# The weighted combine of half the token tiles as matmuls with diagonal weights, in an RG-LRU and expert block

## The chip, the cores and the metric

One of the eight cores of a Trainium2 chip. The metric is the device time of one execution in microseconds (us); lower is better. TensorE (PE) does matmuls, VectorE (DVE), ScalarE (ACT) and GpSimd (POOL) elementwise work, SyncE (SP) issues DMAs. ACT and POOL can issue DMAs too. Each engine works through its own queue of instructions in order.

## The reference

2048 tokens of 128 features, as 8 sequences of 256. With `xn = layernorm(x)` the result is `x + attn(xn) + ffn(xn)`.

`attn` runs two gated linear recurrences (forward and backward in time) over `gelu(xn)`, halves the sum of their output projections, adds `xn`, and ends as `gelu(...) @ ld_W + ld_b + xn`.

`ffn` is a mixture of 16 experts with 2 choices a token:

```
probs = sigmoid(xf @ gate_w.T);  top_vals, sel = top_k(probs, 2)
weights = top_vals / (top_vals.sum(-1) + 1e-6)
slot = position of (token, choice) in its expert, up to a capacity of 320, else dropped
out_padded[e] = gelu(padded[e] @ w1[e]) @ w2[e]
out[t] = weights[t, 0] * row(t, 0) + weights[t, 1] * row(t, 1)     # 0 where dropped
```

The last line, summed with x, xn and the `ld` product, is the final combine that the change is about.

## The kernel before, in words

Everything is in float32. Tokens are 16 tiles of 128 (`NT`), with the token in the partition; the attention part works on chunks of four tiles (512 columns, `NC` = 4), with the feature in the partition. There is no scheduler: each engine's program is written out by hand, in its block, and the order of the work is that order, with semaphores (`wait_ge`) between the engines.

First come layernorm, routing (logits, top two, ranks, slots) and the recurrences, to about 62 us. From 24 to 60 us POOL scatters the rows of xn to their expert slots in DRAM (`slot_rows`, L329). Then come the experts, 16 of them in 4 rounds of 4: SP loads rows by pairs of experts, TensorE transposes them (L881), does the first product (L891), ScalarE the gelu (L489), TensorE the second product (L903), VectorE copies the results to `ye` (L698, L699), and POOL scatters them (L344) to `choice_rows` in DRAM, where the row of token t and choice k lies at 2t + k. A pair of experts is 5 scatters; `s_back[0]` and `s_back[1]` count those of the even and the odd pairs. The last ten scatters go out after TensorE is done with the experts.

The end of the kernel, which the change touches:

- TensorE: after the last expert, 16 matmuls (L947) make `gelu(...) @ ld_W` with tokens in the partition, four tiles in each of the PSUM banks 0 to 3 (`LD`). A float32 matmul of this kernel is two records in the trace, so L947 has 32.
- VectorE: `acc`, which holds x + xn since L714, gets the bias row `ldb` (L733) and then the four banks (L737).
- SP: waits for all scatters (L272), then issues six loads of `back` (L274), one for each entry of `PIECES`; `back[:, j, :]` holds both rows of a token, 256 columns. Then it issues an output DMA for each piece as the piece is done (L277), and waits for all of them.
- ScalarE: as a piece lands, it multiplies the second choice's rows by their weights (L515), except for the last piece.
- VectorE: as a piece lands, it adds the first choice's rows times their weights to `acc` (L743, scalar_tensor_tensor, one operation for a tile). The second choice is added by POOL for pieces 1, 2 and 3 (L353), by VectorE for pieces 0 and 4 (L756), and for piece 5 by VectorE with weights and all (L750).

`weight[:, k, j:j+1]` is a column, the weight of each token of tile j for its choice k. `keep_warm(b, n)` (L799) is n bfloat16 matmuls of 512 columns into bank b, whose result nobody reads; the kernel before has 18 of them, all before 20 us. `ident` is the identity matrix.

Of the kernel before, what the change touches and what calls it, by code (L numbers as in the profile page):

```python
# [6 lines left out]
def rglru_moe(nc, x_in, w_att, w_gate, cols_in, ldb_in, w1_in, w2_in, y_out):  # L7
# [11 lines left out]
    ALU = mybir.AluOpType  # L19
    ACT = mybir.ActivationFunctionType  # L20
    AX = mybir.AxisListType

    P = 128
    T = 2048
    SEQ = 256
    NT = T // P
# [4 lines left out]
    GROUPS = [(0, 4), (4, 12), (12, 16)]  # L31


    PIECES = [(0, 2), (2, 6), (6, 9), (9, 12), (12, 14), (14, 16)]
    POOL_PIECES = (1, 2, 3)
    GT = max(end - start for start, end in GROUPS)
    CW = TC * P
    E = 16
# [26 lines left out]
    with ctx:  # L65
        def sb(name, shape, dt=fp32):
            return ctx.enter_context(nc.sbuf_tensor(name, shape, dt))

        def sem(name):
            return ctx.enter_context(nc.semaphore(name))  # L70
# [51 lines left out]
        hid = sb("hid", [P, 2, FB, 3 * P])  # L122
        ye = sb("ye", [P, 2, PT, P])
        back = sb("back", [P, NT, K * P])

        ps = ctx.enter_context(nc.psum_tensor("ps", [P, 8, 512], fp32))

# [55 lines left out]
        s_turn = sem("s_turn")  # L183
        s_back = [sem(f"s_back{r}") for r in range(2)]
        s_res = [sem(f"s_res{n}") for n in range(len(PIECES))]
        s_second = sem("s_second")
        s_acc = [sem(f"s_acc{n}") for n in range(len(PIECES))]
        s_first = sem("s_first")
        s_out = sem("s_out")

        x_ap = x_in.rearrange("p (j d) -> p j d", d=P)
# [3 lines left out]
        def bank(b, n=512):  # L195
            return ps[:, b, 0:n]
# [25 lines left out]
        def _(sp):  # L222
# [47 lines left out]

            for r in range(2):
                sp.wait_ge(s_back[r], 16 * PT * (NP // 2))  # L272
            for n, (start, end) in enumerate(PIECES):
                sp.dma_start(back[:, start:end, :], choice_ap[:, start:end, :]).then_inc(s_res[n], 16)  # L274
            for n, (start, end) in enumerate(PIECES):
                sp.wait_ge(s_acc[n], 1)
                sp.dma_start(out_ap[:, start:end, :], acc[:, start:end, :]).then_inc(s_out, 16)  # L277
            sp.wait_ge(s_out, 16 * len(PIECES))
# [2 lines left out]
        def _(pool):  # L281
# [54 lines left out]
            with pool.Fori(0, NP // 2) as it:  # L336
                for r in range(2):
                    for n in range(PT):


                        if n in (0, 2):
# [2 lines left out]
                        pool.indirect_dma_start(  # L344
                            choice_rows, bass.IndirectOffsetOnAxis(tags[:, r, n:n + 1], 0),
                            ye[:, r, n, :], None, bounds_check=last_id, oob_is_err=False).then_inc(s_back[r], 16)


            for i, n in enumerate(POOL_PIECES):
                start, end = PIECES[n]  # L350
                pool.wait_ge(s_first, i + 1)
                pool.wait_ge(s_second, n + 1)
                nc.gpsimd.tensor_tensor(acc[:, start:end, :], acc[:, start:end, :], back[:, start:end, P:2 * P],  # L353
                                        ALU.add).then_inc(s_acc[n], 1)

        @block.scalar
        def _(act):
# [151 lines left out]


            act.wait_ge(s_weight, 1)
            for n, (start, end) in enumerate(PIECES[:-1]):
                act.wait_ge(s_res[n], 16)
                for j in range(start, end):
                    last = nc.scalar.activation(back[:, j, P:2 * P], back[:, j, P:2 * P], ACT.Copy,  # L515
                                                scale=weight[:, 1, j:j + 1])
                last.then_inc(s_second, 1)

        @block.vector
        def _(dve):  # L520
# [209 lines left out]
            results(it, 3)  # L730


            then_wait(nc.vector.tensor_tensor(acc[:], acc[:], ldb[:].unsqueeze(1).to_broadcast([P, NT, P]), ALU.add))  # L733
            for c in range(NC):
                dve.wait_ge(s_ld_ps, c + 1)
                a = acc[:, c * TC:(c + 1) * TC, :].rearrange("p j d -> p (j d)")
                then_wait(nc.vector.tensor_tensor(a, a, bank(LD[c]), ALU.add))  # L737

            dve.wait_ge(s_weight, 1)
            for n, (start, end) in enumerate(PIECES):  # L740
                dve.wait_ge(s_res[n], 16)
                for j in range(start, end):
                    last = nc.vector.scalar_tensor_tensor(acc[:, j, :], back[:, j, 0:P], weight[:, 0, j:j + 1],  # L743
                                                          acc[:, j, :], ALU.mult, ALU.add)
                if n in POOL_PIECES:
                    last.then_inc(s_first, 1)
                elif n == len(PIECES) - 1:
                    then_wait(last)
                    for j in range(start, end):
                        last = nc.vector.scalar_tensor_tensor(acc[:, j, :], back[:, j, P:2 * P],  # L750
                                                              weight[:, 1, j:j + 1], acc[:, j, :], ALU.mult, ALU.add)
                    last.then_inc(s_acc[n], 1)
                else:
                    then_wait(last)
                    dve.wait_ge(s_second, n + 1)
                    nc.vector.tensor_tensor(acc[:, start:end, :], acc[:, start:end, :], back[:, start:end, P:2 * P],  # L756
                                            ALU.add).then_inc(s_acc[n], 1)

        @block.tensor
        def _(pe):  # L760
# [178 lines left out]
            down(it, 2)  # L939
            down(it, 3)  # L940

            for c in range(NC):
                for i in range(TC):
                    j = c * TC + i
                    last = mm(ps[:, LD[c], i * P:(i + 1) * P], xg_t[:, j * P:(j + 1) * P], watt[:, W_LD, :],  # L947
                              start=True, stop=True, skip_group_check=True)
                last.then_inc(s_ld_ps, 1)


# [29 lines left out]
```

## Time and profile before

| what | us |
|---|---|
| median of 3 runs | 143.61 (143.56 to 144.35) |
| the profiled execution, its own time | 142.94 |
| its span, first to last instruction | 141.1 |
| PE busy | 98.7 (70%) |
| DVE busy | 82.7 (59%) |
| POOL busy | 79.5 (56%) |
| ACT busy | 57.7 (41%) |
| mean granted clock of TensorE | 0.917 of full |

All times in the rows count from the start of the span. "SPq" is SP's queue, where DMAs are issued; the time of such a row is the issue, not the transfer. A row of the timeline that ends in xN merges N instructions; its length runs from the start of the first to the end of the last. In the rows by window, (xN) is the number of instructions. A granted clock of 1.00 is 2.4 GHz and 0.50 is 1.2 GHz.

### The profile page before, as it was taken

The page shows a single profiled execution, that of the slowest core. Times are in us where ns is not written, and L with a number is a line of the kernel's source. Part 1 is how long each engine was busy: PE and PEld are TensorE (multiplying, and loading weights), DVE is VectorE, ACT ScalarE, POOL GpSimd, SP SyncE. Part 2 cuts the span into 40 slices and gives each one's busy share as a digit, 9 for nine tenths or more (in the row PEclk, how much of TensorE's full clock was granted, in tenths as well). Part 3 has the DMA queues.
Part 4 walks back from the last instruction along what each step waited for, and adds up shares of the span by engine and source line. Part 5 has one row for each costly group of instructions (what it writes and reads, how often), then busy time and mean ns, then how long its engine had stood idle before and what let it go on. Part 6 is the DMA issues. An engine that isn't in the chain of part 4 may idle for free.

```text
span 141.1 us, 1801 instructions
## 1 busy us (share of the span) xinstructions
PE 98.7 (70%) x501; PEld 64.0 (45%) x501; DVE 82.7 (59%) x228; ACT 57.7 (41%) x98; POOL 79.5 (56%) x96
## 2 busy tenths in 40 slices
PE   0969999979989566666999999899989930000000
PEld 0247674424324111115988989678687930000000
DVE  3698765894999599937535426062332295006970
ACT  4039699866667855624330330312303000005700
POOL 6111157778777877700067777778777887600720
PEclk9999999999999999999999999999999996555555
DMA  4999981821111111145538366584631101049641
GB/s 107 326 387 280 390 360 57 252 72 59 56 37 56 56 56 46 47 114 124 169 93 249 121 216 212 169 234 156 173 100 46 54 28 49 32 125 348 234 151 35
DMA packets 17911, 20.73 MB, mean 147 GB/s; under 512 B 2254, under 2 KB 14288, under 8 KB 17904
## 3 DMA queue, kind: packets, MB, share of 16 engines
q1 hardware_dynamic: 11104, 11.98, 27.2%
q10 hardware_dynamic: 4496, 4.46, 9.8%
q0 software_dynamic: 2304, 4.21, 9.0%
q8 instruction: 3, 0.05, 0.1%
q14 instruction: 4, 0.03, 0.1%
HBM read 10.65 MB, written 10.52 MB: 150 GB/s over the span
## 4 chain that ended last, share of the span: by engine, by line
POOL 25%; issue 22%; PE 19%; DMA 15%; DVE 13%; POOLq 1%; DVEq 0%; ACT 0%; SPq 0%
POOL slot_rows L329 15%; POOL choice_rows L344 10%; PE ps L903 8%; PE ps L891 6%; DMA choice_rows<-ye,tags 5%; DVE acc L743 4%; DMA back<-choice_rows 3%; DMA x<-x_d 3%; DMA xe<-slot_rows 2%; DMA slot_rows<-rows,slot 2%; PE ps L881 2%; PE ps L767 2%; PE ps L777 1%; DVE stats L541 1%; DVE rows L553 1%
## 5 line engine op out<-in xcount | busy, mean ns | idle before, releaser
L344 POOL DMA_INDIRECT choice_rows<-ye,tags x40 | 39.9, 997 | 23.3 <-DVE ye L699 13.0
L329 POOL DMA_INDIRECT slot_rows<-rows,slot x32 | 31.4, 982 | 12.7 <-issue 12.7
L489 ACT ACTIVATE hid<-ps 128x640 f32<-128x640 f32 x16 | 11.3, 704 | 32.7 <-PE ps L891 32.3
L903 PE MATMUL ps<-w,hid 128*128 128x128 f32 x192 | 22.7, 275 | 0.0
L903 PEld LDWEIGHTS ps<-w,hid 128*128 128x128 f32 x192 | 22.1, 192 | 0.2 <-issue 0.2
L891 PE MATMUL ps<-xe_t,w 128*128 128x320 f32 x64 | 18.9, 438 | 1.5 <-DVE xe_t L711 0.9
L796 PE MATMUL ps<-proj,watt 128*128 128x512 f32 x32 | 14.7, 602 | 1.2 <-DVE gate_x L640 1.1
L891 PEld LDWEIGHTS ps<-xe_t,w 128*128 128x128 f32 x64 | 11.5, 190 | 6.0 <-issue 1.5
L703 DVE COPY tags<-xe 128x5 int32<-128x5 int32 x8 | 1.5, 184 | 20.4 <-SPq L261 20.4
L515 ACT ACTIVATE back<-back,weight 128x128 f32<-128x128 f32 x14 | 4.4, 390 | 20.1 <-DMA back<-choice_rows 20.1
L743 DVE SCALAR_TENSOR_TENSOR acc<-back,weight,acc 128x128 f32<-128x128 f32 x16 | 7.0, 500 | 9.6 <-DMA back<-choice_rows 9.6
L796 PEld LDWEIGHTS ps<-proj,watt 128*128 128x128 f32 x32 | 5.5, 189 | 9.6 <-issue 6.9
L803 PE MATMUL ps<-ones 128*128 128x512 bf16 x18 | 7.4, 546 | 3.2 <-POOL ones L305 3.2
L675 DVE TENSOR_TENSOR_SCAN gate_x<-decay,ps 128x512 f32<-128x512 f32 x8 | 9.3, 1200 | 0.0
L698 DVE COPY ye<-ps 128x256 f32<-128x256 f32 x16 | 6.7, 417 | 3.8 <-PE ps L903 3.8
L858 PE MATMUL ps<-gate_x,watt 128*128 128x512 f32 x8 | 4.5, 644 | 5.8 <-DVE gate_x L675 5.8
L688 DVE COPY xe_t<-ps 128x640 f32<-128x640 f32 x7 | 5.8, 825 | 4.5 <-PE ps L881 3.2
L353 POOL TENSOR_TENSOR acc<-acc,back 128x384 f32<-128x384 f32 (+1 forms) x3 | 3.5, 1155 | 8.6 <-ACT back L515 7.9
L787 PE MATMUL ps<-xg_t,watt 128*128 128x512 f32 x16 | 7.7, 602 | 0.1
L316 POOL COPY rows<-rows 128x512 f32<-128x512 f32 x3 | 1.8, 616 | 9.7 <-DVE rows L553 5.9
L372 ACT ACT_TABLE_LOAD x5 | 6.4, 1283 | 1.3 <-PEq L974 1.2
L439 ACT ACTIVATE ps<-ps,cols 128x512 f32<-128x512 f32 x8 | 5.3, 662 | 3.1 <-PE ps L796 3.1
(94 smaller groups left out, 149.0 us busy)
## 6 DMA issues: line engine op xcount, KB each, us to landing
w<-w_d ACTq DMA_DIRECT2D x16, 256.0 KB, 3.4
slot_rows<-empty_rows SPq DMA_DIRECT2D x1, 2580.0 KB, 12.8
xe<-slot_rows SPq DMA_DIRECT2D x7, 322.5 KB, 3.8
choice_rows<-zeros SPq DMA_DIRECT2D x1, 2048.0 KB, 14.3
x<-x_d SPq DMA_DIRECT2D x3, 256.0 KB, 4.9
back<-choice_rows SPq DMA_DIRECT2D x3, 256.0 KB, 6.2
back<-choice_rows SPq DMA_DIRECT2D x2, 384.0 KB, 5.7
choice_rows<-ye,tags POOLq DMA_INDIRECT x40
```

Of the source, the lines that this page charges most:

```text
L329: pool.indirect_dma_start(slot_rows, bass.IndirectOffsetOnAxis(slot[:, k, j:j + 1], 0), rows[:, j, k, :], None, bounds_check=NSLOT - 1, oo ...
L344: pool.indirect_dma_start(choice_rows, bass.IndirectOffsetOnAxis(tags[:, r, n:n + 1], 0), ye[:, r, n, :], None, bounds_check=last_id, oob_ ...
L372: nc.scalar.activation(unused[:, tables[0]:tables[0] + 1], consts[:, 1:2], func)
L489: nc.scalar.activation(hid[:, o, :, o * HALF:o * HALF + CAP], ps[:, HID[o]:HID[o] + FB, 0:CAP], ACT.Gelu).then_inc(s_gelu, 1)
L675: nc.vector.tensor_tensor_scan(gate_x[:, d, way], decay[:, d, way], ps[:, b + d, there], 0.0, ALU.mult, ALU.add).then_inc(s_h, 1)
L698: nc.vector.tensor_copy(ye[:, r, tiles, :], y_ps[:, full, :])
L743: last = nc.vector.scalar_tensor_tensor(acc[:, j, :], back[:, j, 0:P], weight[:, 0, j:j + 1], acc[:, j, :], ALU.mult, ALU.add)
L787: mm(bank(PROJ[d]), watt[:, W_X + d, :], xg_t[:, chunk(c)], start=True, stop=True).then_inc(s_pj_ps, 1)
L796: mm(bank(GATE[2 * d + n]), watt[:, w + d, :], proj[:, d, chunk(c)], start=True, stop=True).then_inc(s_gate_ps, 1)
L803: mm(bank(b), ones[:], ones[:].unsqueeze(1).to_broadcast([P, 4, P]), start=True, stop=True)
L891: last = mm(ps[:, HID[o] + b, 0:CAP], w1[:, r, o, b * P:(b + 1) * P], xe_t[:, r, o * CAP:(o + 1) * CAP], start=True, stop=True)
L903: last = mm(ps[:, RES[o], n * P:(n + 1) * P], hid[:, o, b, n * P:(n + 1) * P], w2[:, r, o, b, :], start=(b == 0), stop=(b == FB - 1))
```

## The change

`PIECES` becomes eight pieces of two tiles. The even ones are combined by TensorE, the odd ones by VectorE, and POOL has no part in the combine.

- ScalarE, after the experts, builds for each of the 8 tiles of the even pieces and each choice a 128 by 128 matrix `diag` with that weight column on its diagonal, from `ident` (16 operations).
- TensorE waits until VectorE has added `ldb` to `acc`. Bank c then gets an identity matmul that puts `acc` of even piece c into its first half, and the four ld products, two tiles (of even piece c) on top of that and two (of odd piece c) into the second half.
- VectorE adds only the second halves to `acc`.
- TensorE then runs 24 keep-warm matmuls once `s_back[0]` is complete, 8 more once `s_back[1]` is, and for each even piece, as it lands, four products of `diag` with rows of `back` on top of the bank.
- The even pieces are loaded by SP, the odd ones by ScalarE's DMA queue. ScalarE copies each finished even piece from PSUM to `acc` and issues its output; SP issues the outputs of the odd pieces.

```diff
--- before.py
+++ after.py
@@ -31,8 +31,10 @@
     GROUPS = [(0, 4), (4, 12), (12, 16)]
 
 
-    PIECES = [(0, 2), (2, 6), (6, 9), (9, 12), (12, 14), (14, 16)]
-    POOL_PIECES = (1, 2, 3)
+    PIECES = [(j, j + 2) for j in range(0, 16, 2)]
+    PE_PIECES = (0, 2, 4, 6)
+    DVE_PIECES = (1, 3, 5, 7)
+    PW = 2
     GT = max(end - start for start, end in GROUPS)
     CW = TC * P
     E = 16
@@ -122,6 +124,7 @@
         hid = sb("hid", [P, 2, FB, 3 * P])
         ye = sb("ye", [P, 2, PT, P])
         back = sb("back", [P, NT, K * P])
+        diag = sb("diag", [P, len(PE_PIECES), PW, K, P])
 
         ps = ctx.enter_context(nc.psum_tensor("ps", [P, 8, 512], fp32))
 
@@ -183,9 +186,11 @@
         s_turn = sem("s_turn")
         s_back = [sem(f"s_back{r}") for r in range(2)]
         s_res = [sem(f"s_res{n}") for n in range(len(PIECES))]
-        s_second = sem("s_second")
+        s_base = sem("s_base")
+        s_ld_added = sem("s_ld_added")
+        s_diag = sem("s_diag")
+        s_sum = sem("s_sum")
         s_acc = [sem(f"s_acc{n}") for n in range(len(PIECES))]
-        s_first = sem("s_first")
         s_out = sem("s_out")
 
         x_ap = x_in.rearrange("p (j d) -> p j d", d=P)
@@ -270,9 +275,11 @@
 
             for r in range(2):
                 sp.wait_ge(s_back[r], 16 * PT * (NP // 2))
-            for n, (start, end) in enumerate(PIECES):
+            for n in PE_PIECES:
+                start, end = PIECES[n]
                 sp.dma_start(back[:, start:end, :], choice_ap[:, start:end, :]).then_inc(s_res[n], 16)
-            for n, (start, end) in enumerate(PIECES):
+            for n in DVE_PIECES:
+                start, end = PIECES[n]
                 sp.wait_ge(s_acc[n], 1)
                 sp.dma_start(out_ap[:, start:end, :], acc[:, start:end, :]).then_inc(s_out, 16)
             sp.wait_ge(s_out, 16 * len(PIECES))
@@ -344,14 +351,6 @@
                         pool.indirect_dma_start(
                             choice_rows, bass.IndirectOffsetOnAxis(tags[:, r, n:n + 1], 0),
                             ye[:, r, n, :], None, bounds_check=last_id, oob_is_err=False).then_inc(s_back[r], 16)
-
-
-            for i, n in enumerate(POOL_PIECES):
-                start, end = PIECES[n]
-                pool.wait_ge(s_first, i + 1)
-                pool.wait_ge(s_second, n + 1)
-                nc.gpsimd.tensor_tensor(acc[:, start:end, :], acc[:, start:end, :], back[:, start:end, P:2 * P],
-                                        ALU.add).then_inc(s_acc[n], 1)
 
         @block.scalar
         def _(act):
@@ -509,12 +508,26 @@
 
 
             act.wait_ge(s_weight, 1)
-            for n, (start, end) in enumerate(PIECES[:-1]):
-                act.wait_ge(s_res[n], 16)
+            for m, n in enumerate(PE_PIECES):
+                start, end = PIECES[n]
                 for j in range(start, end):
-                    last = nc.scalar.activation(back[:, j, P:2 * P], back[:, j, P:2 * P], ACT.Copy,
-                                                scale=weight[:, 1, j:j + 1])
-                last.then_inc(s_second, 1)
+                    for k in range(K):
+                        last = nc.scalar.activation(diag[:, m, j - start, k, :], ident[:], ACT.Copy,
+                                                    scale=weight[:, k, j:j + 1])
+                last.then_inc(s_diag, 1)
+            for r in range(2):
+                act.wait_ge(s_back[r], 16 * PT * (NP // 2))
+            for n in DVE_PIECES:
+                start, end = PIECES[n]
+                act.dma_start(back[:, start:end, :], choice_ap[:, start:end, :]).then_inc(s_res[n], 16)
+
+            for m, n in enumerate(PE_PIECES):
+                start, end = PIECES[n]
+                act.wait_ge(s_sum, m + 1)
+                nc.scalar.copy(acc[:, start:end, :].rearrange("p j d -> p (j d)"),
+                               bank(LD[m], PW * P)).then_inc(s_acc[n], 1)
+                act.wait_ge(s_acc[n], 1)
+                act.dma_start(out_ap[:, start:end, :], acc[:, start:end, :]).then_inc(s_out, 16)
 
         @block.vector
         def _(dve):
@@ -730,31 +743,28 @@
             results(it, 3)
 
 
-            then_wait(nc.vector.tensor_tensor(acc[:], acc[:], ldb[:].unsqueeze(1).to_broadcast([P, NT, P]), ALU.add))
-            for c in range(NC):
+            nc.vector.tensor_tensor(acc[:], acc[:], ldb[:].unsqueeze(1).to_broadcast([P, NT, P]),
+                                    ALU.add).then_inc(s_base, 1)
+            dve.wait_ge(s_base, 1)
+            for c, n in enumerate(DVE_PIECES):
+                start, end = PIECES[n]
                 dve.wait_ge(s_ld_ps, c + 1)
-                a = acc[:, c * TC:(c + 1) * TC, :].rearrange("p j d -> p (j d)")
-                then_wait(nc.vector.tensor_tensor(a, a, bank(LD[c]), ALU.add))
+                a = acc[:, start:end, :].rearrange("p j d -> p (j d)")
+                nc.vector.tensor_tensor(a, a, ps[:, LD[c], PW * P:2 * PW * P], ALU.add).then_inc(s_ld_added, 1)
 
             dve.wait_ge(s_weight, 1)
-            for n, (start, end) in enumerate(PIECES):
+            for c, n in enumerate(DVE_PIECES):
+                start, end = PIECES[n]
+                dve.wait_ge(s_ld_added, c + 1)
                 dve.wait_ge(s_res[n], 16)
                 for j in range(start, end):
                     last = nc.vector.scalar_tensor_tensor(acc[:, j, :], back[:, j, 0:P], weight[:, 0, j:j + 1],
                                                           acc[:, j, :], ALU.mult, ALU.add)
-                if n in POOL_PIECES:
-                    last.then_inc(s_first, 1)
-                elif n == len(PIECES) - 1:
-                    then_wait(last)
-                    for j in range(start, end):
-                        last = nc.vector.scalar_tensor_tensor(acc[:, j, :], back[:, j, P:2 * P],
-                                                              weight[:, 1, j:j + 1], acc[:, j, :], ALU.mult, ALU.add)
-                    last.then_inc(s_acc[n], 1)
-                else:
-                    then_wait(last)
-                    dve.wait_ge(s_second, n + 1)
-                    nc.vector.tensor_tensor(acc[:, start:end, :], acc[:, start:end, :], back[:, start:end, P:2 * P],
-                                            ALU.add).then_inc(s_acc[n], 1)
+                then_wait(last)
+                for j in range(start, end):
+                    last = nc.vector.scalar_tensor_tensor(acc[:, j, :], back[:, j, P:2 * P], weight[:, 1, j:j + 1],
+                                                          acc[:, j, :], ALU.mult, ALU.add)
+                last.then_inc(s_acc[n], 1)
 
         @block.tensor
         def _(pe):
@@ -939,14 +949,33 @@
             down(it, 2)
             down(it, 3)
 
-
-
-            for c in range(NC):
+            pe.wait_ge(s_base, 1)
+            for c, n in enumerate(PE_PIECES):
+                start, end = PIECES[n]
+                mm(ps[:, LD[c], 0:PW * P], ident[:], acc[:, start:end, :].rearrange("p j d -> p (j d)"),
+                   start=True, stop=False, skip_group_check=True)
                 for i in range(TC):
                     j = c * TC + i
                     last = mm(ps[:, LD[c], i * P:(i + 1) * P], xg_t[:, j * P:(j + 1) * P], watt[:, W_LD, :],
-                              start=True, stop=True, skip_group_check=True)
+                              start=False, stop=(i >= PW), skip_group_check=True)
                 last.then_inc(s_ld_ps, 1)
+
+            pe.wait_ge(s_gelu, 4 * (NP // 2) + 2)
+            pe.wait_ge(s_back[0], 16 * PT * (NP // 2))
+            keep_warm(HID[1] + 1, 24)
+            pe.wait_ge(s_back[1], 16 * PT * (NP // 2))
+            keep_warm(HID[1] + 1, 8)
+            for m, n in enumerate(PE_PIECES):
+                start, end = PIECES[n]
+                pe.wait_ge(s_diag, m + 1)
+                pe.wait_ge(s_ld_added, m + 1)
+                pe.wait_ge(s_res[n], 16)
+                for j in range(start, end):
+                    to = ps[:, LD[m], (j - start) * P:(j - start + 1) * P]
+                    for k in range(K):
+                        last = mm(to, diag[:, m, j - start, k, :], back[:, j, k * P:(k + 1) * P],
+                                  start=False, stop=(k == K - 1), skip_group_check=True)
+                last.then_inc(s_sum, 1)
 
 
 def kernel(**inputs):
```

## Rows read from the trace of the kernel before

**Rows 1.** The chain of waits from 95 us: start, us, what.

```profile
121.88 2.17 DMA choice_rows<-ye,tags
...
124.55 4.73 DMA back<-choice_rows
...
136.45 0.26 DVEq L65
```

**Rows 2.** Per microsecond: us, busy of each engine, PEclk, DMA share, GB/s.

```profile
125.00:126.00 1.00, 0.00 (x0) 0.00 (x0) 0.00 (x0) 0.00 (x0) 0.00 (x0) 0.50 0.60 143
...
130.00:131.00 1.00, 0.00 (x0) 0.00 (x0) 1.00 (x5) 1.00 (x5) 0.26 (x1) 0.50 1.08 360
```

**Rows 3.** Timeline of SP: start, us, engine, line, operation.

```profile
124.13 3.45 SPq L274 DMA_DIRECT2D back<-choice_rows  x6
...
126.67 0.91 SPq L274 DMA_DIRECT2D back<-choice_rows  x1
```

**Rows 4.** DMA issues: count, KB each, us from issue to landing.

```profile
back<-choice_rows SPq DMA_DIRECT2D x3, 256.0 KB, 6.2
...
out_d<-acc SPq DMA_DIRECT2D x3, 128.0 KB, 2.0
```

**Rows 5.** Timeline of all engines, the end.

```profile
132.37 1.04 POOL L353 TENSOR_TENSOR acc<-acc,back 128x384 f32<-128x384 f32 x1 [0.23 <-DVE acc L743]
...
135.45 0.61 DVE L743 SCALAR_TENSOR_TENSOR acc<-back,weight,acc 128x128 f32<-128x128 f32 x2
...
136.10 0.61 DVE L750 SCALAR_TENSOR_TENSOR acc<-back,weight,acc 128x128 f32<-128x128 f32 x2
...
136.74 0.33 SPq L277 DMA_DIRECT2D out_d<-acc  x1
```

**Rows 6.** Timeline of VectorE, two short stretches.

```profile
129.31 1.44 DVE L743 SCALAR_TENSOR_TENSOR acc<-back,weight,acc 128x128 f32<-128x128 f32 x5 [1.02 <-DMA back<-choice_rows]
...
132.47 1.08 DVE L743 SCALAR_TENSOR_TENSOR acc<-back,weight,acc 128x128 f32<-128x128 f32 x1
```

**Rows 7.** Timeline of all engines, from the last expert.

```profile
108.03 0.71 ACT L489 ACTIVATE hid<-ps 128x640 f32<-128x640 f32 x1 [0.37 <-PE ps L891]
...
110.51 3.74 PE L947 MATMUL ps<-watt,xg_t 128*128 128x128 f32 x32
...
114.50 1.97 POOL L344 DMA_INDIRECT choice_rows<-ye,tags  x1 [0.30 <-issue]
...
115.66 2.85 DVE L737 TENSOR_TENSOR acc<-acc,ps 128x512 f32<-128x512 f32 x4
```

**Rows 8.** Granted clock (PEclk) in two windows of 0.2 us.

```profile
117.40:117.60 0.20, 0.00 (x0) 0.00 (x0) 0.20 (x1) 0.00 (x0) 0.20 (x1) 1.00 0.00 0
...
117.60:117.80 0.20, 0.00 (x0) 0.00 (x0) 0.19 (x1) 0.00 (x0) 0.15 (x1) 0.50 0.00 0
```

**Rows 9.** Groups by line and form: count, busy us, mean ns, idle before.

```profile
L384 ACT COPY xn_t<-ps 128x512 f32<-128x512 f32 x4 | 2.1, 593 | 2.5 <-PE ps L767 2.5
...
L515 ACT ACTIVATE back<-back,weight 128x128 f32<-128x128 f32 x14 | 4.4, 390 | 20.1 <-DMA back<-choice_rows 20.1
...
L947 PE MATMUL ps<-watt,xg_t 128*128 128x128 f32 x32 | 3.7, 275 | 0.0
```

**Rows 10.** Timeline of TensorE, the start.

```profile
9.69 1.86 PE L777 MATMUL ps<-wgate,xn_t 128*128 128x16 f32 x8 [0.77 <-ACT xn_t L384]
...
11.39 1.87 PE L803 MATMUL ps<-ones 128*128 128x512 bf16 x4
...
14.87 0.47 PE L767 MATMUL ps<-ident,rows 128*128 128x128 f32 x1
...
15.61 0.60 PE L767 MATMUL ps<-ident,rows 128*128 128x128 f32 x4
...
17.28 0.59 PE L803 MATMUL ps<-ones 128*128 128x512 bf16 x2
...
18.52 0.38 PE L803 MATMUL ps<-ones 128*128 128x512 bf16 x1
```

## The prediction, made before the changed kernel was run

> **What bounds the kernel now.** I read the chain of waits first, from its end. The kernel ends with a fixed order of things: the last scatter of expert rows is issued by POOL and landed at 124.05, SP then issues the loads of `back`, the chain follows a load of `back` until 129.31, and from there to 136.71 it is VectorE's [rows 1]. So two limits follow each other in the last 17 us: until 124.05 the scatters, which the change leaves alone; from then on a transfer of 2 MB, and the combine that runs behind it.
>
> How far behind? The per-microsecond view shows the 16 DMA engines at a share of 0.60 in the first microsecond and over 1 later, at 360 GB/s [rows 2]. The last of the six loads is issued at 126.67 [rows 3]; loads of its size took 6.2 us in the median of three, so it landed at about 132.9 [rows 4]. The last combine ends at 136.71 [rows 5], so VectorE trails the transfer by 3.8 us. Why it trails is in its own rows: five scalar_tensor_tensor took 1.44 us together while POOL was idle (0.27 us apart), but a single one took 1.08 us, and it lies under POOL's add from 132.37 [rows 5, 6]. There are three such adds, each with an operation stretched beside it. The end is: last output issued at 136.74, 0.03 us behind VectorE [rows 5], landed 2.0 us later [rows 4], span over at 141.1. From the last issue to the end are 4.4 us, and I keep them.
>
> **The change, part by part.**
>
> Up to 110.5 nothing changes. ScalarE is done with the experts at 108.74 [rows 7]; it now builds 16 diagonal tiles, at 0.39 us each [rows 9] 6.2 us, to about 115.0. It has nothing else before the loads land (the first at about 127), so this costs nothing. If that cover were gone it would be 6.2 us.
>
> *The ld matmuls move behind VectorE.* They started at 110.51; now TensorE waits for `s_base`, the end of the add of ldb, behind which the adds out of PSUM start at 115.66 [rows 7]. A gap of 5.1 us. The 32 records of before took 3.74 us, 0.117 each [rows 7]. Each of four banks now has those 8 (0.94 us) and an identity matmul over 256 columns, two records of at most twice 0.117: 0.47. So 1.4 us a bank, 5.6 in all at the full clock, 11.2 at the half.
>
> Which clock? In the trace the last matmul ended at 114.25 and the granted clock fell to 0.50, the lower level of 1.2 GHz, at 117.6, 3.4 us later [rows 7, 8]. The new gap is longer, so I take it to have fallen. How soon it comes back has one place to be read: the start of the kernel. TensorE worked with no gap from 9.69; four 512-column matmuls at 11.39 took 1.87 us, where at full pace they would take 1.01 (0.38 for one, and 0.59 less 0.38, or 0.21, for each further one); a transpose at 14.87 still took 0.47, and four from 15.61 took 0.60 together [rows 10]. So half pace until about 15.1, 5.4 us after the work began without gap. With 5.4 us here, half of that time is lost: the ld matmuls end at 115.65 + 5.6 + 2.7 = 123.95. Bounds: 121.25 if the clock never fell, 126.85 if all of it runs at half.
>
> *Keep-warm matmuls.* 24 wait for the first set of scatters, the last of which POOL issues from 114.50 to 116.47 [rows 7], so that it is over by about 119, and 8 for the second, landed at 124.05; neither holds them. 32 by 0.21 are 6.8 us: to 130.8 (128.1 with no fall). They stand in TensorE's queue ahead of the first sum, whose data I expect at about 128. This is the new wait, and it costs up to 2.7 us at the first piece.
>
> *VectorE's base add* of four halves of a bank: a whole bank takes 0.69 us [rows 7], so under 0.5 us each, behind each bank of TensorE's. It ends at about 124.4, and nothing needs it before 127.
>
> *Loads on two queues.* SP issues four of 256 KB, ScalarE four. Issuing took 3.45 us on SP alone [rows 3] and would take some 1.8 on each. But the bytes are the same and the engines are full from the second microsecond on [rows 2]; what can be won is part of the 0.4 missing in the first one. I take the last landing at 132.8; ends 132.5 and 134.3 (the second if the smaller pieces and the two queues cost each other a quarter of the 6 us of transfer). The Trainium skill has a rule that speaks against this part ("DMA: Bandwidth & Descriptors", section "Issuing engines are not separate DMA queues"): DMAs started from several engines run on the same 16 engines and interleave, and only the sequencer's time of issue is saved. By it the last landing stays where it was, 0.1 us later than my value, and the trace agrees with its ground, a full set of engines under one queue.
>
> *VectorE's half.* Four pieces of two tiles, each four operations. The present last piece is just that pattern: from 135.45 to 136.71, 1.26 us [rows 5]. POOL has no adds any more, so the stretched operations go and it keeps up with the landings: last piece 132.8 + 0.05 + 1.26 = 134.1.
>
> *TensorE's half.* Two tiles by two diagonals by two records: 8 by 0.117 = 0.94 us a piece, 3.75 for four without gaps, and 0.16 for the last to drain (0.275 for one less 0.117) [rows 9]. From 130.8 that ends at 134.7, which is later than the landing would allow (132.8 + 0.05 + 0.94 + 0.16 = 133.95). Then ScalarE copies 256 columns out of PSUM: between 0.39 for 128 and 0.59 for 512 [rows 9], by columns 0.46. So 134.7 + 0.05 + 0.46 = 135.2, and its DMA issue at 135.22. ScalarE's own chain for a piece (copy, wait, 0.35 of issue) is 0.9 us, under the 0.94 of TensorE, so it doesn't bound.
>
> **The sum.** Last output issued at 135.22 instead of 136.74: 1.5 us less, TensorE's chain ending last, VectorE 1.1 us ahead of it. The profiled execution took 142.94 us with a span of 141.1; I expect a span of 139.6 and 141.4 for that execution. The median of the runs shown is 143.61, so 142.1 us.
>
> **Rivals.**
>
> *A: the end follows the last landing.* The clock doesn't fall in the gap, or is back early. For it: only 1.7 us lie between the expected fall (110.57 + 3.4) and the restart. Against it: the fall 3.4 us after the last matmul. Then TensorE is ready at 128.1, its last sum ends at 133.95, the issue is at 134.5: 2.25 us less, 141.3 us.
>
> *B: the loads land later, and there is no gain worth measuring.* Each piece shares the engines with one of the other queue, and early outputs get between the loads. With a last landing at 134.3 the sum ends at 135.45, issue 136.0: 0.75 less, 142.9 us. For it: pieces of four tiles are cut in two and outputs now go out on both queues. Against it: the outputs wait behind the loads of their own queue, and the bytes and the rate are as before.
>
> *C: slower, through the clock.* If TensorE stays at half for R us after 115.65, its chain ends at 115.65 + 5.6 + 6.8 + 3.75 + 0.16 + R/2, that is 132.0 + R/2, and the issue at 132.5 + R/2. It meets the old 136.74 at R = 8.4. At R = 12 the issue is at 138.5: 1.8 us more, 145.4 us; with the half clock to the very end (11.2 of ld, 13.4 of keep-warm, 7.5 of sums) some 155. For it: at the start of the kernel TensorE had done matmuls already before 9.69, so that the 5.4 us may be only the last part of what the clock took. Against it: here nothing interrupts TensorE, from the ld matmuls to the last keep-warm one.
>
> **Numbers.** Forecast 0.44 (own range 141.6 to 142.7), A 0.27, B 0.20, C 0.09. A measurement of this kernel can tell about 1%, 1.4 us, from no change: the line is at 142.2. A lies under it, and a little over half of the forecast: faster 0.53. The rest of the forecast and B are within 1%: 0.38. Slower 0.09. The range that leaves out no more than 2 in 10 goes from 140.9 (A with a landing at 132.5) to 143.6 (B, and C up to its point of decision).
>
> **What would show it.** In the profile after: the granted clock at 0.50 when the ld matmuls start, back within 4 to 7 us, and their end at about 124; the keep-warm block ending at 130 to 131, behind the first landing at about 128; TensorE's sums 0.94 us a piece with no wait for a DMA; all scalar_tensor_tensor near 0.35 us; ScalarE's last copy about 1 us behind VectorE's last operation; DMA engines full from 126 to 132. It is wrong if the sums wait for a landing (A), if the last landing is past 133.5 (B), if the sums' records are 0.23 us apart (C), or if the scatters end at another time than 124.

## The result, and the profile after

The changed kernel takes 140.06 us (median of 4 runs, 139.41 to 142.52) against 143.94 for the kernel before (4 runs): a ratio of 0.9715, 95% interval 0.9658 to 0.9772, so 2.9% faster. The forecast was 142.1 with a range of 140.9 to 143.6. The direction was right; the gain is more than twice the 1.5 us forecast, and the time lies outside the range. One of the four runs of the changed kernel (142.52 us), like the profiled executions of b_pool_one, a_fine and a_fine_warm below, was more than 1.5% above the fastest of its kernel; the ratios leave such runs out. The profiled execution took 139.86 us with a span of 138.1.

The chain of waits after the change, at its end (start, us, what), against [rows 1]:

```profile
126.79 7.07 DMA back<-choice_rows
...
133.99 1.14 PE ps L976 x8
...
135.16 0.37 ACT acc L527
```

It follows a load to 133.85, then one sum of TensorE and one copy of ScalarE. No keep-warm matmul is in it. The timeline of all engines:

```profile
109.55 0.70 ACT L488 ACTIVATE hid<-ps 128x640 f32<-128x640 f32 x1 [0.37 <-PE ps L901]
...
113.16 2.36 DVE L746 TENSOR_TENSOR acc<-acc,ldb 128x2048 f32<-128x2048 f32 x1
...
115.57 1.22 PE L955 MATMUL ps<-acc,ident 128*128 128x256 f32 x2 [3.38 <-DVE acc L746]
...
121.68 1.05 PE L959 MATMUL ps<-watt,xg_t 128*128 128x128 f32 x8
...
122.57 7.07 PE L813 MATMUL ps<-ones 128*128 128x512 bf16 x32
...
125.35 1.91 SPq L280 DMA_DIRECT2D back<-choice_rows  x4
...
125.35 2.03 ACTq L522 DMA_DIRECT2D back<-choice_rows  x4
...
129.48 2.28 PE L976 MATMUL ps<-back,diag 128*128 128x128 f32 x16
...
133.99 1.13 PE L976 MATMUL ps<-back,diag 128*128 128x128 f32 x8 [0.54 <-DMA back<-choice_rows]
...
134.77 0.61 DVE L765 SCALAR_TENSOR_TENSOR acc<-back,weight,acc 128x128 f32<-128x128 f32 x2
...
135.16 0.37 ACT L527 COPY acc<-ps 128x256 f32<-128x256 f32 x1 [1.29 <-PE ps L976]
...
135.56 0.34 ACTq L530 DMA_DIRECT2D out_d<-acc  x1
```

The experts end later than in the profile before, but VectorE's add of `ldb` ends at 115.52 (115.62 before), and TensorE starts there. The ld matmuls end at 122.73, the keep-warm block at 129.64; the first sum starts at 129.48, while the last keep-warm matmul drains. The later sums wait for a landing: the last one starts at 133.99, behind an idle time of 0.54 us that a load ended. VectorE's last operation ends at 135.38, ScalarE's copy at 135.53, and the last output is issued at 135.56. TensorE's clock and the DMA engines per microsecond (the last three columns are granted clock, DMA share and GB/s), against [rows 2, 8]:

```profile
115.00:116.00 1.00, 0.43 (x1) 0.43 (x2) 0.52 (x1) 0.00 (x0) 1.00 (x1) 0.75 0.00 0
...
116.00:117.00 1.00, 1.00 (x4) 0.82 (x4) 0.00 (x0) 0.00 (x0) 0.69 (x2) 0.50 0.08 29
...
118.00:119.00 1.00, 1.00 (x5) 0.91 (x4) 0.39 (x1) 0.00 (x0) 0.94 (x1) 0.55 0.16 50
...
119.00:120.00 1.00, 1.00 (x10) 0.97 (x10) 0.03 (x1) 0.00 (x0) 0.76 (x1) 1.00 0.19 66
...
126.00:127.00 1.00, 1.00 (x6) 0.49 (x5) 0.00 (x0) 0.00 (x0) 0.00 (x0) 1.00 0.42 91
...
130.00:131.00 1.00, 0.91 (x8) 0.74 (x8) 0.87 (x3) 0.37 (x1) 0.00 (x0) 1.00 1.09 350
```

The clock fell to 0.50 at the end of the gap, at about 115.5, and was back at 118.9, 3.3 us after TensorE had started again. The DMA engines fill about as before: counted from the first load issue, their share is 0.72 in the second microsecond and 0.96 in the third, against 0.73 and 1.05. (The row shown with 0.42 starts 0.65 us behind the issue, the one with 0.60 in [rows 2] 0.87 us behind it.) They are then full at 350 GB/s. By line and form, against [rows 6, 9]:

```profile
L976 PE MATMUL ps<-back,diag 128*128 128x128 f32 x32 | 4.4, 282 | 1.2 <-DMA back<-choice_rows 1.1
...
L761 DVE SCALAR_TENSOR_TENSOR acc<-back,weight,acc 128x128 f32<-128x128 f32 x8 | 2.5, 349 | 7.1 <-DMA back<-choice_rows 7.1
```

VectorE's scalar_tensor_tensor all take 0.35 us now. The issues (count, KB, us to landing), against [rows 3, 4]:

```profile
back<-choice_rows SPq DMA_DIRECT2D x4, 256.0 KB, 5.3
...
back<-choice_rows ACTq DMA_DIRECT2D x4, 256.0 KB, 5.7
...
out_d<-acc ACTq DMA_DIRECT2D x4, 128.0 KB, 2.2
```

**Where the time went.** Two stretches tell it, measured from the first load issue, since what lies ahead of it was not changed:

| kernel | first load issue | last output issue | between | span | behind the last issue |
|---|---|---|---|---|---|
| before | 124.13 | 136.74 | 12.61 | 141.1 | 4.4 |
| after | 125.35 | 135.56 | 10.21 | 138.1 | 2.5 |

The first stretch is 2.4 us shorter; I had it 1.5 shorter. The second, which I had kept at 4.4 us, is 1.8 shorter. The loads start 1.2 us later in the profile after; 1.05 of that are there when the first result is scattered (72.15 against 71.10), in code that is the same. The profile of before is an execution 1.0 us under the median of its kernel, and that of b_no_pool below, with the same code up to there, issues its first load at 127.14. So this is variation from execution to execution, and the comparisons below start at the first load issue.

So the first question was what stood behind the last output issue in the kernel before. The view of SP's waits names TensorE, which had been idle since 114.25:

```profile
SPq L65 <- PEq L65: 2.3, 1, 2.3
```

The instructions at the end of the program, of the kernel before (name, count, ns, start), say otherwise. Each engine that reaches the end of its program runs a DRAIN, and all meet in an EVENT_SEMAPHORE:

```profile
L65 PEldq DRAIN  x1: 2200/2200/2200, 112.1 to 112.1; - x1
...
L65 POOLq DRAIN  x1: 7050/7050/7050, 133.9 to 133.9; - x1
...
L65 DVEq DRAIN  x1: 651/651/651, 136.1 to 136.1; - x1
...
L65 SPq DRAIN  x1: 13/13/13, 138.8 to 138.8; - x1
...
L65 SPq EVENT_SEMAPHORE  x1: 17/17/17, 141.1 to 141.1; - x1
```

SP is through at 138.8. POOL's DRAIN is entered with its last add at 133.89 and ends at 140.9, 6.0 us after that add has ended (134.92); the engines meet at 141.1. TensorE's is long over. After the change POOL has nothing to do behind its scatters:

```profile
L67 POOLq DRAIN  x1: 14860/14860/14860, 115.2 to 115.2; - x1
...
L67 PEldq DRAIN  x1: 1113/1113/1113, 134.1 to 134.1; - x1
...
L67 SPq DRAIN  x1: 13/13/13, 137.8 to 137.8; - x1
...
L67 SPq EVENT_SEMAPHORE  x1: 17/17/17, 138.0 to 138.0; - x1
```

Its DRAIN ends at about 130.0 (115.2 + 14.9), 6.0 us after the end of the last scatter issue (124.07), and the engines meet 0.2 us after SP. This became theory 1: the kernel before ended 6.0 us after POOL's last instruction, and not with its last output. The rival, theory 2, was the reading that the waits suggest: TensorE, idle and at the half clock, holds up the end.

### The profile page after: what moved, and what is told of

Read it like the earlier page. It is cut to its first block, busy times and chain, and to the rows that moved or that the text cites. A ratio compares the mean times of both kernels' runs of the same rounds, so it can differ in the third digit from the quotient of the medians.

```text
span 138.1 us, 1948 instructions
## 1 busy us (share of the span) xinstructions
PE 115.3 (83%) x573; PEld 74.9 (54%) x573; DVE 78.4 (57%) x224; ACT 59.5 (43%) x104; POOL 76.8 (56%) x93
## 4 chain that ended last, share of the span: by engine, by line
PE 29%; DVE 26%; issue 16%; DMA 14%; POOL 10%; POOLq 2%; SPq 1%; ACT 1%; DVEq 0%
POOL choice_rows L351 10%; DVE gate_x L688 6%; PE ps L913 6%; DMA choice_rows<-ye,tags 6%; DMA back<-choice_rows 5%; PE ps L901 5%; PE ps L797 4%; PE ps L787 3%; DVE gate_x L653 3%; DMA x<-x_d 3%; PE ps L806 3%; DVE decay L656 2%; DVE norm L660 2%; POOLq L67 2%; PE ps L777 2%
## 5 line engine op out<-in xcount | busy, mean ns | idle before, releaser
L813 PE MATMUL ps<-ones 128*128 128x512 bf16 x50 | 15.0, 449 | 3.2 <-POOL ones L312 3.2
L901 PEld LDWEIGHTS ps<-xe_t,w 128*128 128x128 f32 x64 | 11.6, 190 | 6.4 <-DVE xe_t L701 1.5
L813 PEld LDWEIGHTS ps<-ones 128*128 128x128 bf16 x50 | 5.8, 121 | 9.0 <-POOL ones L312 3.2
L527 ACT COPY acc<-ps 128x256 f32<-128x256 f32 x4 | 1.5, 372 | 19.1 <-PE ps L976 19.1
L797 PE MATMUL ps<-xg_t,watt 128*128 128x512 f32 x16 | 8.9, 692 | 0.0
L392 ACT ACTIVATE proj<-ps,cols 128x512 f32<-128x512 f32 x8 | 5.4, 684 | 3.6 <-PE ps L797 3.5
```

The lines of the kernel that those rows point to most:

```text
L797: mm(bank(PROJ[d]), watt[:, W_X + d, :], xg_t[:, chunk(c)], start=True, stop=True).then_inc(s_pj_ps, 1)
L813: mm(bank(b), ones[:], ones[:].unsqueeze(1).to_broadcast([P, 4, P]), start=True, stop=True)
L901: last = mm(ps[:, HID[o] + b, 0:CAP], w1[:, r, o, b * P:(b + 1) * P], xe_t[:, r, o * CAP:(o + 1) * CAP], start=True, stop=True)
```

## The experiments

Ratios are to the kernel before, run beside each on the same chip; not all experiments ran on one chip. The table has the two stretches of each profile, in us.

| kernel | load issue to last output issue | behind it | POOL's DRAIN ends | span | ratio (95%) |
|---|---|---|---|---|---|
| before | 12.6 | 4.4 | 140.9 | 141.1 | 1 |
| b_no_pool | 11.4 | 2.3 | 131.8 | 140.8 | 0.983 (0.976 to 0.990) |
| b_pool_one | 12.4 | 2.3 | 139.3 | 140.4 | 0.981 (0.974 to 0.988) |
| a_pool_late | 9.7 | 5.9 | 141.3 | 141.5 | 1.005 (1.000 to 1.010) |
| a_pool_wait | 9.9 | 5.9 | 141.8 | 142.1 | 1.007 (1.000 to 1.014) |
| after_again | 10.8 | 2.3 | 130.2 | 138.6 | 0.971 (0.967 to 0.974) |
| a_no_warm | 10.1 | 2.5 | 131.0 | 138.9 | 0.971 (0.965 to 0.977) |
| a_warm48 | 11.6 | 2.3 | 130.0 | 139.2 | 0.984 (0.976 to 0.992) |
| a_bridge | 10.0 | 2.5 | 131.4 | 139.2 | 0.975 (0.970 to 0.980) |
| a_one_queue | 10.1 | 2.4 | 130.4 | 138.2 | 0.975 (0.971 to 0.978) |
| a_fine | 10.4 | 2.3 | 131.5 | 139.5 | 0.968 (0.963 to 0.973) |
| a_fine_warm | 10.8 | 2.4 | 129.8 | 138.3 | 0.965 (0.961 to 0.970) |

### POOL and the end of the program

**b_no_pool**, the kernel before with all adds of the second choice on VectorE:

```diff
-    POOL_PIECES = (1, 2, 3)
+    POOL_PIECES = ()
```

> The kernel before, with the three adds of POOL given to VectorE, nothing else. VectorE by the rows of before: three adds more of 0.55 to 0.69 us, 2.5 us of stretched operations less, one wait for ScalarE at the first large piece: its end moves from 136.71 to about 137.0, the last output issue to 137.05. Theory 1 (the end of the kernel before was set by POOL: its last add ended at 134.92, its DRAIN at the end of the program at 140.95, 6.0 us later, and only then could the cores' engines finish): the time from the last output issue to the end of the span falls from 4.4 to 2.5 us, the span to 139.5, 1.6 us less, ratio to before about 0.989. Theory 2 (the end waits for TensorE, idle and at the half clock for 27 us, which is whom the page names): the tail stays at 4.4 us, span 141.4, ratio 1.00.

2.3 us behind the last output issue, as theory 1 has it, with TensorE idle and at the clock of 0.50 to the end, which speaks against theory 2. The last output issue was to come 0.3 us later by my count, and comes 1.2 us earlier, counted from the first load issue. About 0.8 of that lies ahead of VectorE's work: its second piece starts 4.4 us behind the first load issue (131.50 less 127.14), 5.2 in the kernel before (129.31 less 124.13). The stretched operations are gone; by line, the kernel before and then b_no_pool:

```profile
L743 DVE SCALAR_TENSOR_TENSOR acc<-back,weight,acc 128x128 f32<-128x128 f32 x16 | 7.0, 500 | 9.6 <-DMA back<-choice_rows 9.6
...
L743 DVE SCALAR_TENSOR_TENSOR acc<-back,weight,acc 128x128 f32<-128x128 f32 x16 | 4.7, 345 | 11.4 <-DMA back<-choice_rows 11.3
```

The ratio is 0.983. So this one line of the kernel before, which adds work to VectorE, brings 1.7 of the 2.9%.

**b_pool_one**, one add left on POOL:

```diff
-    POOL_PIECES = (1, 2, 3)
+    POOL_PIECES = (1,)
```

> The kernel before with only the first of POOL's three adds left (piece 1), the others by VectorE. Theory 1: POOL's add ends at about 132.1, its DRAIN 6.0 us later at 138.1, which is earlier than the last output has landed (last issue at 136.75, landing 2.0 later): tail 2.5 us as without POOL, although POOL still works, span about 139.2, ratio about 0.987. Theory 2: tail 4.4, span 141.1, ratio 1.00. A third reading (any POOL arithmetic in the combine costs the tail, wherever it is) would leave the tail at 4.4 too.

```profile
L65 POOLq DRAIN  x1: 7278/7278/7278, 132.0 to 132.0; - x1
...
L65 SPq DRAIN  x1: 13/13/13, 140.2 to 140.2; - x1
...
L65 SPq EVENT_SEMAPHORE  x1: 17/17/17, 140.3 to 140.3; - x1
```

POOL's only add is entered at 132.0, its DRAIN is over at 139.3, and SP is through at 140.2: the 6.0 us are there, but hidden, and the engines meet behind SP. Not POOL's work as such but the place of its last instruction decides. The ratio is 0.981, and here the first stretch is nearly that of the kernel before (12.4 against 12.6 us), so nearly all of the gain is the 2.1 us behind the last issue.

**a_pool_late**, the changed kernel with a useless memset on POOL behind the last sum:

```diff
+            pool.wait_ge(s_sum, len(PE_PIECES))
+            nc.gpsimd.memset(empty_rows[:, 0, 0:1], 0.0)
```

> The changed kernel, and one memset of a single column on POOL that waits for the last sum of TensorE (135.13 in the profile after). Nobody waits for it and nothing reads what it writes. Theory 1: its DRAIN ends 6.0 us later, at about 141.3: tail after the last output issue 5.7 us instead of 2.5, span up by 3.2 us, ratio to before about 0.994. Theory 2: no change, tail 2.5 us, ratio as the changed kernel's 0.972.

```profile
L67 POOLq DRAIN  x1: 6082/6082/6082, 135.2 to 135.2; - x1
...
L67 SPq DRAIN  x1: 13/13/13, 138.1 to 138.1; - x1
...
L67 SPq EVENT_SEMAPHORE  x1: 17/17/17, 141.5 to 141.5; - x1
```

SP is through at 138.1 and POOL at 141.3. The memset took 0.10 us and costs the whole gain: 1.005. TensorE was busy until 135.2 here and at the full clock until 139.8, so theory 2 has fallen. The view of SP's waits names TensorE in this kernel too, for 3.4 us. The ratio is not the 0.994 expected, though: the last stretch is 3.4 us or 2.4% longer than in the changed kernel, as forecast, but the ratio moved by 3.4%. What makes up the other 1% stays open.

**a_pool_wait**, the same without the memset, so that POOL only waits:

```diff
+            pool.wait_ge(s_sum, len(PE_PIECES))
```

> The changed kernel where POOL waits for the last sum of TensorE, and then does nothing more (a_pool_late without its memset). If the 6.0 us count from POOL's last instruction with work in it (its last scatter issue, ended at 124.07 in the profile after): DRAIN over at once after the wait, at about 135.2, tail 2.3 to 2.5 us, ratio 0.971. If they count from whenever POOL reaches the end of its program: DRAIN to 141.3, tail 5.7 us, ratio 1.00 as with the memset.

```profile
L67 POOLq DRAIN  x1: 5957/5957/5957, 135.9 to 135.9; - x1
...
L67 SPq DRAIN  x1: 13/13/13, 138.7 to 138.7; - x1
...
L67 SPq EVENT_SEMAPHORE  x1: 17/17/17, 142.0 to 142.0; - x1
```

The second reading holds: with no work at all behind the wait, the DRAIN takes 5.96 us from the moment POOL arrives at it (the ratio is 1.007, with 1.00 expected; it too moved by more than the last stretch did). It is a cost of the end of POOL's program, not of an operation.

### TensorE's queue, the clock and the keep-warm matmuls

**after_again**, the changed kernel unaltered:

> The changed kernel once more, unaltered, beside the two below on the same chip. Ratio to before about 0.972; tail after the last output issue 2.3 to 2.5 us.

The ratio is the same, but its profile shows the other case of my forecast (timeline of TensorE):

```profile
117.02 1.22 PE L955 MATMUL ps<-acc,ident 128*128 128x256 f32 x2 [5.18 <-DVE acc L746]
...
122.30 0.87 PE L955 MATMUL ps<-acc,ident 128*128 128x256 f32 x2
...
125.23 7.07 PE L813 MATMUL ps<-ones 128*128 128x512 bf16 x32
...
132.13 3.73 PE L976 MATMUL ps<-back,diag 128*128 128x128 f32 x32
```

and by window, with the granted clock third from the right:

```profile
122.60:123.00 0.40, 0.40 (x2) 0.29 (x2) 0.37 (x1) 0.00 (x0) 0.35 (x1) 0.68 0.00 0
```

TensorE starts at 117.02 and works through two banks and into the third at the half clock; the clock is back at about 122.85 (0.68 of full on average from 122.6 to 123.0), 5.8 us after the start. The keep-warm block ends at 132.3, and the four sums run without a gap, 3.73 us, to 135.86. The last output issue is 10.8 us behind the first load issue, against 10.2 in the first profile. So the step was right in kind and is at work in some executions, at 0.6 us.

**a_warm48**, 16 keep-warm matmuls more:

```diff
-            keep_warm(HID[1] + 1, 8)
+            keep_warm(HID[1] + 1, 24)
```

> The changed kernel with 48 keep-warm matmuls instead of 32, so that TensorE comes free for the sums 3.4 us later, at about 133.1 on the time scale of the profile after, behind two of the four landings. If TensorE's queue sets the end from there (the step of my prediction, with its start at 130.8): four sums without a gap take 3.75 us, the last ends at 137.0 instead of 135.13, 1.9 us later, ratio to before about 0.985. If the last landing still sets it: no change, 0.972.

```profile
122.40 10.52 PE L813 MATMUL ps<-ones 128*128 128x512 bf16 x48
...
132.76 3.73 PE L976 MATMUL ps<-back,diag 128*128 128x128 f32 x32
```

3.73 us for four sums from 132.76, to 136.5; the last output issue is 1.4 us further behind the first load issue than in the first profile, where 1.9 were expected, and the ratio is 0.984. So holding TensorE's queue does have a price; only the kernel as it is stands just at the edge of it.

**a_bridge**, 20 keep-warm matmuls ahead of the wait for VectorE's base:

```diff
+            keep_warm(HID[1] + 1, 20)
             pe.wait_ge(s_base, 1)
```

> The changed kernel with 20 more keep-warm matmuls in the gap ahead of the wait for VectorE's base, 4.3 us of a gap of 3.4 to 5.1, so that the clock does not fall and all ld matmuls run at the full rate (ld matmuls and identities 5.6 us instead of 7.2). Theory 1 (the end follows the last landing, TensorE has slack): the keep-warm block ends 1 to 1.7 us earlier, nothing changes at the end, ratio about 0.972. My prediction's term (TensorE's queue sets the end): 0.7 to 1.4 us less, ratio 0.963 to 0.967.

```profile
113.64 4.48 PE L813 MATMUL ps<-ones 128*128 128x512 bf16 x20
...
117.96 0.59 PE L956 MATMUL ps<-acc,ident 128*128 128x256 f32 x2
```

The clock stayed at 1.00 and the ld part took 5.5 us (117.96 to 123.4), as counted. But the 20 matmuls were too many for the gap: VectorE's base was ready at 116.90, and they held TensorE 1.1 us longer. The keep-warm block still ended 3.6 us behind the first load issue, against 4.3 and 6.8 in the two profiles of the changed kernel. Three of four sums then waited for a load, the last output issue came 10.0 us behind the first load issue, and the ratio is 0.975, not lower: theory 1's case, where the last landing sets the end.

**a_no_warm**, no keep-warm matmuls ahead of the sums:

```diff
-            keep_warm(HID[1] + 1, 24)
             pe.wait_ge(s_back[1], 16 * PT * (NP // 2))
-            keep_warm(HID[1] + 1, 8)
```

> The changed kernel without its 32 keep-warm matmuls ahead of the sums. The ld matmuls end at about 122.7, so the granted clock is down to 0.5 when the first data lands at about 129.5, and the eight records of a sum are 0.23 us apart instead of 0.12. Theory 1 (end = last landing + one sum + copy + output, tail 2.5 us whatever the clock): last sum about 1.1 us later, ratio to before about 0.979. Theory 2 (the tail hangs on TensorE's clock): tail 4.4 us on top, 2.9 us later in all, ratio about 0.992. My prediction's term (keep-warm holds up the sums) would have it no later at all or earlier.

The ratio is 0.971, the same as with them: neither the 0.979 that theory 1 had for sums at the half clock, nor the 0.992 of theory 2. The windows of the profile tell why:

```profile
130.00:131.00 1.00, 1.00 (x5) 1.00 (x6) 0.40 (x2) 0.00 (x0) 0.00 (x0) 0.50 1.08 370
...
134.00:135.00 1.00, 1.00 (x8) 1.00 (x8) 0.96 (x5) 0.16 (x1) 0.00 (x0) 0.80 0.86 298
```

The sums began at 129.99 at the clock of 0.50, and the clock was back at 134.4, 4.4 us later, with the sums as TensorE's only work: by ScalarE's copies behind them the four ended at 132.05, 133.76, 135.02 and 135.96, 2.1, 1.7, 1.3 and 0.9 us apart. The last output issue is 10.1 us behind the first load issue. TensorE at half is fast enough for the first pieces here, and the last piece is summed at the full clock. The keep-warm matmuls brought nothing that could be measured.

### The loads

**a_one_queue**, all loads issued by SP:

```diff
-            for n in PE_PIECES:
-                start, end = PIECES[n]
+            for n, (start, end) in enumerate(PIECES):
                 sp.dma_start(back[:, start:end, :], choice_ap[:, start:end, :]).then_inc(s_res[n], 16)
...
-            for n in DVE_PIECES:
-                start, end = PIECES[n]
-                act.dma_start(back[:, start:end, :], choice_ap[:, start:end, :]).then_inc(s_res[n], 16)
```

> The changed kernel with all eight loads of back issued by SP, in the order of the pieces, and none by ScalarE. If the 16 DMA engines are the bound of the loads whatever queue issues them: the first piece lands earlier (about 2.9 us after its issue instead of 3.9), the last one at the same 8.5 to 8.8 us after the first issue; the last output issue stays 10.2 to 10.6 us behind the first load issue, ratio to before within 0.3% of the changed kernel's 0.9715. If the second queue brings the loads in earlier: last landing 0.5 us or more later than with two queues, ratio about 0.976.

10.1 us and 0.975 (0.971 to 0.978) against 0.971 and 0.9715 of the two measurements of the changed kernel: one queue will do, within 0.4%. The Trainium skill's rule ("DMA: Bandwidth & Descriptors", section "Issuing engines are not separate DMA queues") is borne out, and so is its ground: with either the engines are full at 350 GB/s.

**a_fine** and **a_fine_warm**, the last load of each queue in two tiles (a_fine also leaves out the 32 keep-warm matmuls, a_fine_warm has them):

```diff
+                if n == PE_PIECES[-1]:
+                    sp.dma_start(back[:, start:start + 1, :], choice_ap[:, start:start + 1, :]).then_inc(s_res[n], 16)
+                    sp.dma_start(back[:, start + 1:end, :], choice_ap[:, start + 1:end, :]).then_inc(s_tile[0], 16)
...
+                    if n == PE_PIECES[-1] and j > start:
+                        pe.wait_ge(s_tile[0], 16)
```

(the same for ScalarE's queue and VectorE's last piece)

> The changed kernel without keep-warm matmuls and with the last load of each queue cut into two single tiles, each tile combined as it lands. If the end is last landing + what is left to do behind it: half a sum (0.47 us at the full clock) and half of VectorE's 1.26 us come off the end, 0.4 to 0.5 us, last output issue about 9.7 us behind the first load issue, ratio to before 0.968. If the smaller loads land later by as much, or the sums are still at the half clock: 0.972.

> The changed kernel with all its keep-warm matmuls and with the last load of each queue cut into two single tiles, combined as they land (a_fine had no keep-warm, and its sums began at the half clock). If the end is the last landing and what is left behind it: 0.4 to 0.5 us less than the changed kernel, last output issue 9.7 us behind the first load issue, ratio 0.3 to 0.4% under the changed kernel's. If smaller loads land as much later: no difference.

0.968 and 0.965, against 0.971 for the unaltered kernel beside the second. The sign is the expected one in both, the size roughly, but the intervals overlap (0.961 to 0.970 against 0.967 to 0.974), and the profiles don't show it: 10.4 and 10.8 us from first load issue to last output issue, where 9.7 was expected. In a_fine's the clock was at 0.50 until 136.0, through the first three sums; in a_fine_warm's TensorE waited 1.90 us for the load of its third piece. It isn't settled that this beats the changed kernel.

## Why the prediction was wrong, point by point

1. **What bounds the end.** Right that the scatters end first, that the loads take some 8 us at full engines, that POOL's adds made VectorE trail them further, and that this would be gone: all scalar_tensor_tensor are at 0.35 us. But POOL's adds were not the whole of the 3.8 us: the stretching came to 2.3 us (16 of these operations take 7.0 us in the kernel before, 4.7 in b_no_pool).
2. **"From the last issue to the end are 4.4 us, and I keep them."** This step failed. 2.0 us of landing were in [rows 4], and what remained, 2.4 us, I left without asking who was late. It was POOL, whose program the change shortens: its DRAIN of 6.0 us ended at 140.9. Behind the change the stretch is 2.5 us. b_no_pool and b_pool_one take it away from the kernel before, a_pool_late and a_pool_wait put it back into the changed one. With 1.8 us less the forecast would have been 140.3, against 140.06 measured; that the two lie so close is partly luck, as the stretch ahead of it was off too (point 4) and the median of before came out 0.3 us higher than the one I started from. I had put POOL's adds down as a cost to VectorE alone.
3. **The ld matmuls and the clock.** The fall in the gap was right. The 5.4 us to its return lie between the two profiles: 3.3 in the first, 5.8 in the second. With 3.3 the ld part ended at 122.7, not 123.95.
4. **Keep-warm as the new wait.** 6.8 us forecast, 7.07 with the last one's drain. In the first profile TensorE waits for loads again behind it, 0.56 and 0.54 us ahead of the last two sums, so it costs nothing at the end (rival A's picture: sums that wait for landings, 10.2 us where A had 10.4); in the second it costs 0.6 us. Between first load issue and last output issue the forecast had 11.1 us; it is 10.2 to 10.8, so this term was 0.3 to 0.9 too large.
5. **Sums, copy, loads.** Eight records in 0.94 and 1.13 with drain, as worked out. The copy out of PSUM takes 0.37 us, less than the 0.46 between its neighbours. TensorE's last landing came 8.5 us after the first issue and VectorE's last one by 8.8 (its work on it starts at 134.12); 8.7 was forecast. The second queue brought nothing, as the rows had it.
6. **Rivals.** B and C did not come: the loads are not late, and the clock comes back. None of the rivals held the end of the program, which is why the range missed.

How the gain divides: taking POOL out of the combine alone gives 1.7% (b_no_pool, interval 1.0 to 2.4%), which holds both its DRAIN and VectorE's stretched operations; moving half of the combine to TensorE with smaller pieces gives the other 1.1 to 1.2%, by the difference of two ratios whose intervals are 0.4 to 0.7% wide on either side, so between about 0.3 and 2%. The smaller pieces without TensorE, all on VectorE, were not run, so how much of this is TensorE's is open. The profiles agree: 11.4 us between the issues without POOL, 10.2 to 10.8 with TensorE.

## What to carry to other kernels

Account for the end of the program like for any other wait: list when each engine reaches its own end, and what it still has to do there. Here POOL needs 6.0 us, and each other engine 0.2 us or less, so give it its last work 4 us or more before the last output is issued, or none. A wait that a view puts on an engine idle for 27 us is a question, not an answer; the DRAIN rows of all engines answered it. And filler matmuls that keep the clock up are worth a test without them, when the real work behind them waits for data anyway.

## What the runs showed of the hardware that was not expected

POOL's DRAIN at the end of its program ended 5.96 to 5.98 us after POOL's last add, memset, scatter issue or bare wait in all 13 profiles, against 0.01 us for SP and 0.65 for VectorE with its last operation in it. At the start of the program, ahead of any indirect DMA, POOL's DRAIN is short; of the kernel before:

```profile
L974 POOLq DRAIN  x1: 188/188/188, 0.3 to 0.3; - x1
```

The Trainium skill ("VectorE: DVE Perf Modes", section "The DRAIN you can't avoid") has the DRAINs of the preamble and postamble at about 12 ns on all five engines. SP's 13 ns agree with it; POOL's don't, and the measurement decides. Why POOL's takes so long at the end was not tried: every kernel here issues its indirect DMAs from POOL earlier on, and none without them was run.
